# Two kinds of attention over graphs on eight cores: ScalarE, not TensorE, places six more key masks in PSUM

## The edit

In the second and third group ScalarE also places the masks of the tiles 7, 11 and 14, behind the exponentials of the tiles that held their banks before: tile 3 for 7, tile 7 for 11, tile 10 (in the third group 12) for 14. TensorE does these six products no longer. The fourth group keeps its five.

```diff
-PLACED = tuple(S_TILES * group + i for group in range(1, GROUPS * B) for i in PLACED_IN_GROUP)
+PLACED_IN_MIDDLE = (0, 1, 5, 7, 9, 11, 13, 14)
+PLACED = tuple(S_TILES * group + i for group in range(1, GROUPS * B)
+               for i in (PLACED_IN_MIDDLE if group < GROUPS * B - 1 else PLACED_IN_GROUP))
```

## What the kernel has to compute

```python
x = layernorm(x + L0(x, W, a, adj))                      # graph attention, one head
# second layer, for each graph
q, k, v = ((x @ W.T).reshape(n, 8, 32) for W in (Wq, Wk, Wv))
scores = einsum('qhd,khd->hqk', q, k) / sqrt(32)
scores = where(adj != 0, scores, -inf)                   # the mask
attn = softmax(scores, axis=-1)
c = einsum('hqk,khd->qhd', attn, v).reshape(n, 256)
gate = sigmoid(concatenate([c, x]) @ Wg.T + bg)
x = layernorm(x + gate * x + (1 - gate) * c)
```

## Where the time went without the edit

| | before |
|---|---|
| time, median of three runs | 163.48 us |
| the three runs | 177.84, 162.84, 163.48 us |
| time of the profiled execution | 163.22 us |
| its span (slowest core, core 3) | 161.1 us |
| spans of the cores 0 to 7 | 159.2, 157.7, 159.0, 161.1, 160.4, 160.2, 159.2, 158.2 us |
| their mean granted clock | 0.987, 0.987, 0.987, 0.972, 0.970, 0.976, 0.987, 0.987 |
| busy: TensorE, VectorE, ScalarE, GpSimd | 90%, 73%, 51%, 45% |

### Its profile

How to read it: one execution, slowest core, us unless ns; L and a number is a source line. 1 busy time by engine, 2 the same in 40 slices (tenths; PEclk the granted TensorE clock), 3 DMA queues, 4 the chain that set the end, 5 groups by cost and what they waited for, 6 DMA issues and landing times.

```text
span 161.1 us, 2301 instructions; the slowest of 8 cores (157.7 to 161.1 us)
## 1 busy us (share of the span) xinstructions
PE 144.6 (90%) x765; PEld 94.3 (59%) x765; DVE 117.0 (73%) x301; ACT 81.7 (51%) x159; POOL 72.3 (45%) x82
## 2 busy tenths in 40 slices
PE   4999999995998989999999599998999999998850
PEld 4789999884777557764425234344438566643650
DVE  0559597786898699897729348489775498998592
ACT  3124967205225244276684647446765359862722
POOL 3305180081227920000199960999968300764621
PEclk9999999999999999999999759999999999999997
DMA  4999998000099930059119900000000000000303
GB/s 75 256 349 280 331 312 285 23 0 0 28 243 224 225 67 2 0 156 221 24 19 243 194 1 1 5 4 0 0 2 5 1 0 0 0 2 4 116 14 130
DMA packets 9665, 15.48 MB, mean 96 GB/s; under 512 B 949, under 2 KB 3253, under 8 KB 9654
## 3 DMA queue, kind: packets, MB, share of 16 engines
q1 hardware_dynamic: 9654, 15.34, 36.2%
HBM read 7.87 MB, written 1.05 MB: 55 GB/s over the span
## 4 chain that ended last, share of the span: by engine, by line
PE 57%; POOL 15%; DMA 8%; DVE 7%; ACT 5%; SPq 3%; issue 2%; POOLq 1%; DVEq 0%; ACTq 0%
POOL probs L1287 13%; PE s_ps L461 8%; PE av_ps L512 7%; PE st_ps L493 5%; DMA att<-in_xT 5%; PE s_ps L416 4%; PE st_ps L484 4%; DMA k_stack<-xs 4%; PE work_ps L379 4%; PE work_ps L426 4%; SPq L306 3%; PE work_ps L553 2%; PE misc_ps L416 2%; PE av_ps L416 2%; PE s_ps L396 2%
## 5 line engine op out<-in xcount | busy, mean ns | idle before, releaser
L1047 DVE CUSTOM_DVE_ANT_0 s_ps<-s_ps,mask_q 128x512 f32<-128x512 f32 x64 | 43.9, 704 | 15.2 <-PE s_ps L461 14.9
L1287 POOL TENSOR_TENSOR probs<-probs 128x512 f32<-128x512 f32 x28 | 35.3, 1291 | 30.1 <-PE av_ps L512 29.5
L861 ACT ACTIVATE probs<-st_ps 128x512 f32<-128x512 f32 x50 | 28.8, 600 | 25.1 <-PE st_ps L493 21.3
L461 PE MATMUL s_ps<-k_stack,q_stack 96*128 96x512 f32 x64 | 28.3, 452 | 2.1 <-DVE row_max L1047 1.7
L493 PE MATMUL st_ps<-q_stack,k_stack 98*128 98x512 f32 x50 | 26.5, 548 | 0.0
L461 PEld LDWEIGHTS s_ps<-k_stack,q_stack 96*128 96x128 f32 x64 | 12.3, 196 | 17.3 <-DVE row_max L1047 10.1
L512 PE MATMUL av_ps<-probs,v 128*32 128x512 f32 x128 | 17.7, 632 | 0.3 <-ACT probs L861 0.3
L484 PE MATMUL st_ps<-mask_k,ident_bf 128*128 128x512 bf16 x35 | 13.9, 396 | 0.1
L1093 DVE TENSOR_TENSOR probs<-probs 128x2048 f32<-128x2048 f32 (+1 forms) x4 | 8.9, 2218 | 2.7 <-PE av_ps L512 2.3
L493 PEld LDWEIGHTS st_ps<-q_stack,k_stack 98*128 98x128 f32 x50 | 10.1, 202 | 1.0 <-ACT st_ps L839 0.4
L484 PEld LDWEIGHTS st_ps<-mask_k,ident_bf 128*128 128x128 bf16 x35 | 3.4, 98 | 11.9 <-ACT probs L861 7.6
(11 more groups left out here) (195 smaller groups left out, 309.8 us busy)
## 6 DMA issues: line engine op xcount, KB each, us to landing
q_stack<-q_parts SPq DMA_DIRECT2D x12, 256.0 KB, 4.7
k_stack<-xs SPq DMA_DIRECT2D x12, 256.0 KB, 5.9
probs<-in_adjT SPq DMA_DIRECT2D x2, 1024.0 KB, 11.3
adj_in<-in_adj SPq DMA_DIRECT2D x2, 1024.0 KB, 14.4
att<-in_xT SPq DMA_DIRECT2D x2, 512.0 KB, 9.0
y<-in_x SPq DMA_DIRECT2D x2, 512.0 KB, 14.6
out_x<-out_sb SPq DMA_DIRECT2D x4, 256.0 KB, 2.2
w_in<-in_w SPq DMA_DIRECT2D x1, 256.0 KB, 3.4
```

What stands on the lines that cost most here:

```text
L461: pe.matmul(s_ps[:, tile % 2, :], q_stack[0:96, n, s, qt * P:(qt + 1) * P], k_stack[0:96, n, s, :], start=True, stop=True).then_inc(s_read ...
L861: act.activation(probs[:, kt, h4, :], st_ps_of(tile), ACT.Exp, scale=SCALE).then_inc(probs_ready, 1)
L1047: dve.tensor_tensor_reduce(s_ps[:, tile % 2, :], s_ps[:, tile % 2, :], mask_q[:, n, i % NT, :], 1.0, 2 * MASKED, ALU.add, ALU.max, row_max ...
L1287: last = pool.tensor_tensor(probs[:, kt, h4], probs[:, kt, h4], probs[:, kt - 1, h4], ALU.add)
```

## Measured

New time over old: 1.011, so slower.

The kernel after the change takes 164.45 us as a median of 7 runs (164.30 to 165.25), the kernel before 163.8 us (7 runs on the same chip). The ratio is 1.011 with a 95% interval of 1.0085 to 1.0135: slower by about 1.8 us, beyond the noise. (The median of before holds three slow runs of about 178 us; the ratio leaves those out.) The predicted "no change by measure" did not hold.

What follows compares the result with a forecast made beforehand. The prediction took a chain through GpSimd, ScalarE and TensorE by turns as the limit, with core 3 deciding: second group saves some 0.5 us, third loses 0.5 and regains 0.46, sum about -0.5 us; 163.3 us, range 162.2 to 165.3 us.

Steps and rivals of the forecast that it cites:

- no change by measure: Whole kernel: slightly under before, 163.3 us; chance within 2% 0.91, faster by over 2% 0.03, slower 0.06.
- so core 3 decides: Core 3, about -0.5 us in sum, sets the time; cores at full clock, +0.3 us in the second group, are 1.9 us shorter.
- the strongest way to slower: Third group: TensorE waits about 1 us for tile 5, loses its clock again, pays about 1.9 us, for 165.4 us.
- the range: Forecast time of the whole kernel: 162.2 to 165.3 us around 163.3 us.
- The copy on the chain: Tile 7's mask copy on ScalarE, ahead of tile 5's exponential: about 0.5 us, all of it lost in the third group.
- Tile 7 in the second group of a core at half clock: Core 3: slack before the product takes the copy but for 0.1 to 0.2 us; 0.3 of 0.45 us kept.
- Tile 11's product: On the chain in the second and third group: 0.23 us at full clock; some 0.5 us saved with tile 7's in the second.
- busy nearly throughout: TensorE in the second and third group; its stream leads from the first product with the values to the second.
- Tile 14's product in the third group: On the chain there, an estimated 0.23 us; tiles 11 and 14 together give 0.46 us back.
- The copies that fall into idle time of ScalarE: Second and third group: five of ScalarE's six added copies, 0.59 us each, go into its idle time.

## Review

### Why the prediction was wrong

**The main cause.** ScalarE's copy of tile 7's mask stands ahead of the exponential of tile 5, for which TensorE waits. With tile 7's mask alone moved to ScalarE the kernel took 1.0158 of the time before (1.0140 to 1.0176); with all moved but tile 7's, 0.9992 (0.9973 to 1.0010).

It costs in two ways: the exponential ends 0.66 us later, and TensorE runs longer at half clock. One stretch tells them apart, from tile 2's exponential in the second group to the third product with the values in the third. In the profiled execution of before it took 32.4 us on the cores that lost no clock, 33.4 to 33.5 us where 1.7 us was lost and 34.9 us where 3.4 us was; 33.6 us on average. With tile 7 alone it took 36.3 us on average: 35.6 to 36.2 us on five cores that lost 3.4 us in the second group, and 37.0 to 37.2 us on the three that fell to half clock in the third group as well. At the same loss of clock it thus grew by some 0.8 us, which is the delay; the rest of the 2.7 us, some 1.9 us, is the clock (estimates from these times, one execution of each kernel). Its first and last lines, of core 3 before, then with tile 7 alone of core 1 (no fall in the third group) and core 4 (with it):

```profile
90.19 1.09 ACT L861 ACTIVATE probs<-work_ps 128x512 f32<-128x512 f32 x2 [2.14 <-POOL probs L1287]
...
125.13 1.92 PE L512 MATMUL av_ps<-probs,v 128*32 128x512 f32 x16
...
89.83 1.08 ACT L863 ACTIVATE probs<-work_ps 128x512 f32<-128x512 f32 x2 [2.14 <-POOL probs L1289]
...
125.44 1.92 PE L514 MATMUL av_ps<-probs,v 128*32 128x512 f32 x16
...
89.85 1.08 ACT L863 ACTIVATE probs<-work_ps 128x512 f32<-128x512 f32 x2 [2.14 <-POOL probs L1289]
...
127.06 1.92 PE L514 MATMUL av_ps<-probs,v 128*32 128x512 f32 x16
```

**What takes the clock stays open.** Two kinds of run took the copy's two sides apart. Delaying tile 5 with copies that nothing reads, all products kept, cost 0.6% for 0.51 us and 1.3% for 0.83 us, and no core lost its clock in the third group, even behind waits of up to 1.15 us. Leaving tile 7's product out with no delay gave a ratio of 1.0025 (0.9995 to 1.0055), and none lost it there either. With both, three of eight cores lost it there, and four of eight in the changed kernel, 1.7 us each. Between the two delays, the change's 0.66 us would by a straight line come to 1.009 (an estimate from those two runs); tile 7 alone measured 1.016. These runs suggest that the two together cost more than their sum. But when the wait of the changed kernel was filled with products that nothing reads (ratio 1.0086), three of eight cores still fell in the third group, and before TensorE reached that wait; so the wait for tile 5 is not shown to be what starts the fall. Falls also come without the change's doing: at 40 us, ahead of all that it touches, the same wait of 1.87 us took the clock of no core before and of three after.

The Trainium skill (TensorE: Matmul & The Clock Gate, "The HAM clock gate") says that the clock follows how busy TensorE has been recently, and that the same kernel shows other costs depending on the phase; this trace agrees: one and the same idle time of 2.0 us in the second group cost 0, 1.7 or 3.4 us on different cores before. The same page ("A second HAM failure mode") tells of short idle times between groups of matmuls that make the clock swing; the third group with its waits of 0.15 and 0.76 us is of that kind, but a wait of 1.15 us alone took no clock there, so no run here shows that these waits are the reason.

**The step that failed.** The prediction summed core 3, the slowest before, up to -0.5 us with its clock kept as it was ("so core 3 decides"). Both halves of this failed. At the same clock nothing was saved: the stretch above took 34.9 us on the two cores of before that lost 3.4 us (core 3 is one), and 35.3 to 35.6 us in the changed kernel on the four cores that lost just that. And the clock was not kept: the other four cores fell to half clock in the third group as well and took 36.7 to 36.9 us, 1.4 us more. The prediction had named this fall as the strongest way to slower, at 1.9 us, but left it out of its sum. It took the 1.9 us from core 0 as a core at full clock, which it was not: core 0 had lost 1.7 us in the second group, and only the cores 1 and 7 nothing. It also did not see that the longer half clock of the second group, which two cores had before, would come to all eight; this lengthened the mean, while the slowest core already had it. The time, 164.45 us, lies in the range; the direction was missed.

**Terms that were mis-sized.**
- The copy on the chain: "about 0.5 us", since one instruction overlaps the next; 0.66 us measured in the third group (2.56 to 3.22 us from tile 2's exponential to tile 5's). This copy has to wait until the exponential before it has ended, so it does not overlap it.
- Tile 7 in the second group of a core at half clock: the prediction kept 0.3 us. From the start of tile 2's exponential to the product with the values 3.26 us pass (89.50 to 92.76) against 3.42 us before (90.19 to 93.61): 0.16 us.
- Tile 11's product: "0.23 us in each group". It gave back almost nothing: the stretch from the first product with the values to the second goes at VectorE's pace, as the spacing below shows. At full clock in the third group it took 4.29 us after (113.82 to 118.11, core 0) and 4.33 us before (113.74 to 118.07): 0.04 us. In the second group of a core at half clock it took 6.14 us after (92.76 to 98.90) and 6.03 us before (93.61 to 99.64). VectorE takes the row maxima of five score tiles there, back to back; the first and the fifth in its timeline of before (core 3), then of after (core 0):

```profile
115.27 0.70 DVE L1047 CUSTOM_DVE_ANT_0 s_ps<-s_ps,mask_q 128x512 f32<-128x512 f32 x1 [1.03 <-PE s_ps L461]
...
118.23 0.68 DVE L1047 CUSTOM_DVE_ANT_0 s_ps<-s_ps,mask_q 128x512 f32<-128x512 f32 x1
```

```profile
115.35 0.70 DVE L1049 CUSTOM_DVE_ANT_0 s_ps<-s_ps,mask_q 128x512 f32<-128x512 f32 x1 [1.50 <-PE s_ps L463]
...
118.32 0.68 DVE L1049 CUSTOM_DVE_ANT_0 s_ps<-s_ps,mask_q 128x512 f32<-128x512 f32 x1
```

  The maxima start 2.96 and 2.97 us apart, first to fifth, with TensorE one product lighter. TensorE, which by the program may run only two score tiles ahead of them, shows no idle time in this stretch all the same; a TensorE that is "busy nearly throughout" was taken for the limit.

**What held.** Tile 14's product in the third group gave back its 0.23 us (0.25 us measured): 6.88 us from the second product with the values to the next (119.56 to 126.44) against 7.13 us before (118.07 to 125.20). The copies that fall into idle time of ScalarE cost nothing that shows.

### What to carry to other kernels

Before moving work to an idle engine, look at what stands behind the new instruction in that engine's program: here one kind of copy of three (tile 7's in each of two groups), in front of an exponential that TensorE waits for, decided the result (ratio 1.0158 alone), and the other four copies together cost nothing that shows (0.9992). TensorE that gets less work and waits longer may pay for it in clock, so count a shorter TensorE program as a gain only where TensorE itself sets the pace, and price a lost clock on every core, since the slowest one is measured. Busy time of TensorE does not show that it sets the pace: compare the spacing of the engine that it feeds.

### What the runs showed of the hardware that was not expected

- Half clock came in steps: in the eight profiled executions (before, after, six experiments) a core lost 0, 1.7 or 3.4 us in the second group, and 0 or 1.7 us in the third and at 40 us. In the stretch from the second to the third group before, a loss of 1.7 us made the core 1.0 us later and one of 3.4 us 2.5 us (33.4 and 34.9 against 32.4 us).
- The same wait of TensorE of 1.87 us at 40 us took the clock of no core before and of three of eight after, though nothing that was changed had run by then.
- Waits of 1.12 to 1.15 us left the clock at full speed on eight of eight cores, while waits of 0.15 and 0.76 us with one product of 0.23 us less in the stretch came with a fall on three of eight. With the longer of these waits filled by products, three of eight fell too, ahead of it.
- A ScalarE copy of 128x512 from bf16 took 0.59 us into PSUM and 0.62 us into SBUF. The first delayed what followed by 0.66 us and the second by 0.51 us: the first had to wait for the end of the exponential before it, the second began 0.12 us before that end.
